# A one-core network of four layers: three of the first attention's last products are set between its maxima, its mask is added once per bank, and the mixers' kernels are made earlier, with their two buffers swapped

## The chip, the cores and the metric

The program runs on one core of a Trainium2 chip. Measured is the device time of one execution in microseconds, as the median of three runs. One more execution was profiled; all durations below are from it. The engines are TensorE (PE; its weight loads PEld), VectorE (DVE), ScalarE (ACT), GpSimd (POOL) and SyncE (SP), which issues the DMAs.

## The reference, cut to what matters

```python
x = x + _L0_conv_ref(_gn(x), ...)    # attention over 256 pixels
x = x + _L1_conv_ref(_gn(x), ...)    # the layer of the change
t = _to_tokens(x)
t = t + _L2_attn_ref(_ln_t(t), ...)  # linear attention
t = t + _L2_ffn_ref(_ln_t(t), ...)   # spectral filters over time, one of four sets is chosen
t = t + _L3_attn_ref(_ln_t(t), ...)  # attention, 16 heads, 256 tokens
t = t + _L3_ffn_ref(_ln_t(t), ...)   # router and eight experts

# inside _L1_conv_ref (b = 8 batches, t = 16 tokens that are images of 16 x 32, 16 heads)
tokens_norm = instance_norm(tokens, norm1_g, norm1_b)
k = fno_layer(tokens_norm, key_w, ...); q = fno_layer(tokens_norm, query_w, ...); v = fno_layer(tokens_norm, value_w, ...)
dprod = softmax(einsum('bhtd,bhsd->bhts', qf, kf) / scale)
attn = einsum('bhts,bhsd->bhtd', dprod, vf)
attn = instance_norm(fno_layer(attn, proj_w, ...) + tokens, attn_norm_g, attn_norm_b)
m = instance_norm(attn, norm2_g, norm2_b)
m = fno_layer(m, mixer_w1, ..., norm=..., act=gelu)
m = fno_layer(m, mixer_w2, ..., norm=...)
out = instance_norm(m, mixer_out_g, mixer_out_b) + attn
```

## The kernel before, in words

Everything is fp32 and stays in SBUF on 128 partitions: one row for each of 8 batches x 16 tokens. Each engine has a program written out by hand; they meet by named semaphores, and each engine does its instructions strictly in the order written. So the order of the work is that of the code.

The stretch of the change is the second layer, from 39 us to 137 us of the profile.

**Group norm and weights (39 to 50 us).** `group_norm(1)` goes back and forth between DVE, PE and ACT. Behind it PE spreads the value weights over the rows (L963, banks 2, 3, 5, 6), ACT copies them into `x2` to `x5` (L696), and PE runs three dummy products (`idle_early`, L855) until DVE has the normed tokens (`tn_ready`). ACT then takes the exponential of four numbers (L700), from which POOL picks one of the four filter sets by a chain of small instructions up to `choose` (L573).

**Keys, queries, spectra (50 to 84 us).** PE makes spectra of the tokens, and of their heads (`xheads`, L985), and the keys and queries (L1004). DVE meanwhile weighs the heads' spectra for the values. There are eight units; for units 0 to 3 (`weighed`) and for the half of units 4 to 7 that crosses real and imaginary parts (`turned`) this is done first, then the other half of units 4 to 7 in place (`own_product`, L1506, four instructions of 128x1024). Each adds one to the semaphore `weighed`, which counts to 8. The products read the weights in `x2` to `x5`. `turned[0]` and `turned[1]` lie in the buffer `fwd`.

**Scores and softmax (83 to 97 us).** For each of 16 heads PE adds a mask (L1015) and the scores (L1016) into a quarter of banks 4 to 7, four heads to a bank (`s1_ps`). DVE takes maxima out of each bank (L1536), the row maximum, the difference (L1539); ACT the exponential (L729); DVE sum, reciprocal and product (L1543, `prob_ready`). PE transposes the result (L1044), DVE sets it out as `pT` (L1548), and PE applies it to the eight weighed units (L1054), which ends with `attn_spec_ps`.

**Mixers' kernels.** PE makes both mixers' kernels by a product of `kernel_w` with `inv` (L1022), ACT copies the result four times into `kernels` (L726), and SP writes it to DRAM (L439), makes 32 shifted copies there (L443), and reads two matrices of 1 MB back, four DMAs each (L455). In this kernel the first mixer's matrix goes to `fwd`, once `attn_spec_ps` is there, and the second mixer's to `x2` to `x5`, once `weighed` is 8. SP waits for both in its own order.

**Filters of the later layer.** When `weighed` is 8 and the scores are done, POOL zeroes the 128x4096 tile `mdiag` (L578, written in the arena of keys and queries) and makes `phis` (L582 to L584). ACT then copies the chosen filters onto the diagonals of `mdiag` (L735, four copies) ahead of its copy of the attention's result (L738, `attn_spec`). PE's first filter product (L1037) stands right behind L1054 and waits for `phi_ready` and `mdiag_ready`; behind it come the transposes of the attention's result (L1064), the way back from the spectrum (L1070), more filter products, and the two mixers (L1083, n = 0 and 1), each of which waits for its matrix. `keep_clock` (L875) are dummy products that PE runs while it has nothing to wait for.

Of the kernel before, what the change touches and what calls it, by code (L numbers as in the profile page):

```python
# [6 lines left out]
P = 128  # L7
B, TT, HH, C = 8, 16, 16, 32
N = TT * HH
IH, IW = HH, C  # L10
# [223 lines left out]
ALU = mybir.AluOpType  # L234
ACT = mybir.ActivationFunctionType
AX_X = mybir.AxisListType.X
# [28 lines left out]
def build(nc, dram, widths, out):  # L265
    ctx = ExitStack()
    with ctx:
# [18 lines left out]
        ps = ctx.enter_context(nc.psum_tensor("ps", [P, 8, 512], F32))  # L286
# [92 lines left out]


        kernel_w, kernels = sb("kernel_w", P, 4, 2), sb("kernels", 2, 2 * IH, 2 * IW)
        mixer_matrix = ([fwd[:, c, :] for c in range(4)], [t[:, :] for t in (x2, x3, x4, x5)])
        bn6, mv, aff = sb("bn6", P, 6), sb("mv", P, 2), sb("aff", P, 7)

        zeo = tile2(0, 2 * PIX).rearrange("p (h a c) -> p h a c", a=2, c=C)
# [36 lines left out]
        def _(sp):  # L422
# [22 lines left out]
            for n in range(2):  # L445
                if n:

                    sp.wait_ge(sem("weighed"), B)
                else:

                    sp.wait_ge(sem("attn_spec_ps"), 1)
                for c in range(4):
                    first = dram["shifted"][n, :, 4 * c + 1:4 * c + 1 + IH, :].rearrange("w r k -> w (r k)")
                    rows = bass.AP(first.tensor, first.offset, [[IW, 4], *first.ap])
                    sp.dma_start(mixer_matrix[n][c], rows).then_inc(sem(f"mix_in{n}"), 16)  # L455
# [172 lines left out]
        def _(act):  # L628
# [64 lines left out]
            for kind in range(4):  # L693
                act.wait_ge(sem("w_ps"), kind + 1)
                for half in range(2):
                    ins = nc.scalar.copy((w_own, w_other)[kind // 2][half][:, kind % 2 * NPAIR:(kind % 2 + 1) * NPAIR],  # L696
                                         ps[:, KIND_BANKS[kind], half * NPAIR:(half + 1) * NPAIR])
                ins.then_inc(sem("w_ready"), 1)
            act.wait_ge(sem("pick_max"), 1)
            nc.scalar.activation(pick[:, 8:12], pick[:, 4:8], ACT.Exp).then_inc(sem("pick_exp"), 1)  # L700
            act.wait_ge(sem("xkq_ready"), 1)
# [17 lines left out]
            for g in range(4):  # L719
                act.wait_ge(sem("q_ps"), g + 1)  # L720
                nc.scalar.activation(qsb[:, 4 * g:4 * g + 4, :].rearrange("p h n -> p (h n)"), ps[:, g, :], ACT.Copy,
                                     scale=float(QH * QW) ** -0.5).then_inc(sem("q_ready"), 1)
            act.wait_ge(sem("kernel_ps"), 1)
            for down in range(2):
                for across in range(2):
                    nc.scalar.copy(kernels[:, down * IH:(down + 1) * IH, across * IW:(across + 1) * IW],  # L726
                                   ps[0:2, 2, :].rearrange("p (h w) -> p h w", w=IW)).then_inc(sem("kernels"), 1)
            act.wait_ge(sem("s1_less_max"), 1)
            nc.scalar.activation(pc[:, :, :], pc[:, :, :], ACT.Exp).then_inc(sem("prob_exp"), 1)  # L729

# [118 lines left out]
        def _(pe):  # L849
            mm, tp = nc.tensor.matmul, nc.tensor.transpose  # L850

            def idle_early(bank, times, wide=4 * P):

                for _ in range(times):
                    mm(ps[:, bank, 0:wide], ident, x0[:, 0:wide], start=True, stop=True)  # L855
# [104 lines left out]
            for kind in range(4):  # L960
# [1 line left out]
                    at = (2 * kind + half) * P  # L962
                    ins = mm(ps[:, KIND_BANKS[kind], half * NPAIR:(half + 1) * NPAIR], u_rows[:, at:at + P], uT, start=True, stop=True)  # L963
                ins.then_inc(sem("w_ps"), 1)
            idle_early(1, 3)
            pe.wait_ge(sem("tn_ready"), 1)
            turn4(0, lambda c: norm[:, c * P:(c + 1) * P])
            idle_early(1, 1)
# [15 lines left out]
            def onto_heads(b, r):  # L984
                return mm(ps[:, SPECTRA_BANKS[b], :], batch_rows[:, b * P:(b + 1) * P], xtok[:, r], start=(r == 0), stop=(r == 1))  # L985

            pe.wait_ge(sem("xtok_high"), 1)
            for b in range(B - 1):
                onto_heads(b, 0)
# [17 lines left out]
            for g in range(4):  # L1007
                pe.wait_ge(sem("k_ready"), g + 1)
                pe.wait_ge(sem("q_ready"), g + 1)

                if g == 0:
                    pe.wait_ge(sem("uT_high"), 2)
                for h in range(4 * g, 4 * g + 4):
                    at = ps[:, 4 + g, (h % 4) * P:(h % 4 + 1) * P]
                    mm(at, mask1[:, 0, :], mask1[:, 1, :], start=True, stop=False)  # L1015
                    ins = mm(at, qsb[:, h, :], ksb[:, h, :], start=False, stop=True)  # L1016
                ins.then_inc(sem("s1_ps"), 1)

            pe.wait_ge(sem("kernel_w"), 1)
            pe.wait_ge(sem("inv_in"), 16)  # L1020
            for c in range(4):
                ins = mm(ps[0:2, 2, :], kernel_w[:, c, :], inv[:, c, :], start=(c == 0), stop=(c == 3))  # L1022
            ins.then_inc(sem("kernel_ps"), 1)

            pe.wait_ge(sem("mphi_in"), 16)
            pe.wait_ge(sem("choose_ready"), 1)
# [10 lines left out]
                        ins = mm(ps[:, 4 + i % 4, (e % 2) * N:(e % 2 + 1) * N], mdiag[:, e, :], phis[:, :], start=True, stop=True)  # L1037
                    ins.then_inc(sem("hker_ps"), 1)

            keep_clock(3, 2)  # L1040
            keep_clock(3, 1, N)
            pe.wait_ge(sem("prob_ready"), 1)
            for half in range(2):
                ins = tp(ps[:, 4, half * P:(half + 1) * P], pc[:, 8 * half:8 * half + 8, :].rearrange("p h t -> p (h t)"), ident)  # L1044
# [293 lines left out]
        def _(dve):  # L1338
# [183 lines left out]
            dve.wait_ge(sem("weighed"), 4)  # L1522
            for n in range(5, B):
                other_product(n, turned[n - 4]).then_inc(sem("turned_products"), 1)
            for n in range(4, B):
                dve.wait_ge(sem("turned_products"), n - 3)
                own_product(n, two(n)).then_inc(sem("weighed"), 1)

            dve.wait_ge(sem("u_ready"), 1)
            link(V.tensor_reduce(dc_bias[:, 0:1], dc_tmp[:, :], AX_X, ALU.add))  # L1530
            link(V.tensor_scalar(dc_bias[:, 1:2], dc_bias[:, 0:1], col["proj_skip_b"], col["dc_row"], ALU.add, ALU.mult))
            for g in range(4):

                r = slice(4 * g, 4 * g + 4)
                dve.wait_ge(sem("s1_ps"), g + 1)
                link(V.tensor_reduce(pc[:, r, :], ps[:, 4 + g, :].rearrange("p (h b t) -> p h t b", h=4, t=TT), AX_X, ALU.max))  # L1536
            over_t = lambda t: t[:, :].unsqueeze(2).to_broadcast([P, HEADS1, TT])
            link(V.tensor_reduce(negmax1[:, :], pc[:, :, :], AX_X, ALU.max, negate=True))
            V.tensor_tensor(pc[:, :, :], pc[:, :, :], over_t(negmax1), ALU.add).then_inc(sem("s1_less_max"), 1)  # L1539
            dve.wait_ge(sem("prob_exp"), 1)  # L1540
            link(V.tensor_reduce(rowsum1[:, :], pc[:, :, :], AX_X, ALU.add))
            link(V.reciprocal(recip1[:, :], rowsum1[:, :]))
            V.tensor_tensor(pc[:, :, :], pc[:, :, :], over_t(recip1), ALU.mult).then_inc(sem("prob_ready"), 1)  # L1543
            dve.wait_ge(sem("zeroed"), 1)
            dve.wait_ge(sem("probT_ps"), 1)
            for odd in range(2):

                ins = V.tensor_copy(pT[:, :, odd, :].rearrange("p a (q u t) -> p a q u t", u=2, t=TT)[:, :, :, odd, :],  # L1548
                                    ps[:, 4, 0:2 * P].rearrange("p (a q u t) -> p a q u t", a=2, u=2, t=TT)[:, :, :, odd, :])
            ins.then_inc(sem("probT"), 1)  # L1550
            dve.wait_ge(sem("specT_ps"), 1)
            V.tensor_copy(spec[:, 1, :], ps[:, 2, P:2 * P])
            V.tensor_scalar(spec[:, 0, :], ps[:, 2, 0:P], dc_bias[:, 1:2], None, ALU.add).then_inc(sem("specT_dve"), 1)
# [253 lines left out]
```

## Time and profile before

| | us |
|---|---|
| three runs, median (lowest to highest) | 387.5 (386.91 to 387.88) |
| the profiled execution | 387.65 |
| its span, from the first to the last instruction | 385.9 |
| PE, DVE, ACT, POOL busy in the span | 350.5, 257.4, 177.1, 85.8 |

The profiled execution is 0.15 us above the median, and 1.75 us of its time lie outside the span. PE is busy 91% of the span, but that includes the dummy products, so the share says little; waits in the chain that ended last say more. Times in rows are from the start of the span.

### The profile page before, as it was taken

To read this page: it belongs to the slowest core of one execution; us is meant where nothing else is said; L and a number is where in the kernel's file an instruction comes from. 1 tells how busy PE (TensorE), PEld (TensorE's weight loads), DVE (VectorE), ACT (ScalarE), POOL (GpSimd) and SP (SyncE) were. 2 spreads that over 40 slices of the span, in tenths; PEclk is the share of its full clock that TensorE was granted. 3 is DMA by queue.
4 is the path that set the end of the run, shared out by engine and by line. 5 is a ranking of instruction groups with operands and counts; after the bars stand their busy time and mean duration, and the time that the engine had idled before them with its cause. 6 is when DMAs were issued, how large, how long until landed. Compare 5 with 4: busy or idle time off the path is not lost.

```text
span 385.9 us, 7425 instructions
## 1 busy us (share of the span) xinstructions
PE 350.5 (91%) x3005; PEld 203.4 (53%) x3005; DVE 257.4 (67%) x509; ACT 177.1 (46%) x368; POOL 85.8 (22%) x166
## 2 busy tenths in 40 slices
PE   4689689999998999899999999999999999998890
PEld 2464345464464556446957465555555555553480
DVE  4785759997143482800052778989899898964867
ACT  2575339413464241000024076776767767665221
POOL 4874088007020010000000001112111121124306
PEclk9957999999999999999989999999999999999986
DMA  7900000000222000000000000000000000000000
GB/s 246 392 1 3 0 1 2 0 0 2 37 94 101 16 2 4 0 0 2 0 0 2 2 3 2 2 2 3 2 2 2 3 3 2 2 3 0 0 2 27
DMA packets 5045, 9.26 MB, mean 24 GB/s; under 512 B 2322, under 2 KB 2962, under 8 KB 4626
## 3 DMA queue, kind: packets, MB, share of 16 engines
q1 hardware_dynamic: 5012, 8.79, 6.4%
q8 instruction: 24, 0.39, 0.4%
q14 instruction: 9, 0.07, 0.1%
HBM read 8.51 MB, written 0.54 MB: 23 GB/s over the span
## 4 chain that ended last, share of the span: by engine, by line
PE 68%; DVE 14%; DMA 4%; POOL 4%; ACT 3%; SPq 3%; issue 2%; POOLq 0%; DVEq 0%; ACTq 0%
PE ps L1196 18%; PE ps L1217 9%; PE ps L1169 8%; PE ps L1004 5%; PE ps L875 5%; DMA x<-mix_shifted 4%; PE ps L1208 3%; SPq L455 3%; PE ps L1202 2%; PE ps L1190 2%; POOL arena L623 2%; PE ps L1054 1%; DVE wT L1428 1%; PE ps L1228 1%; ACT arena L744 1%
## 5 line engine op out<-in xcount | busy, mean ns | idle before, releaser
L1658 DVE TENSOR_REDUCE negm<-ps 128x2 f32<-128x512 f32 x128 | 85.7, 676 | 18.5 <-PE ps L1196 17.3
L800 ACT ACTIVATE probT<-ps 128x512 f32<-128x512 f32 x128 | 69.5, 594 | 39.8 <-PE ps L1202 39.8
L1202 PE MATMUL ps<-zmax,wq 32*128 32x256 f32 x512 | 75.7, 400 | 0.0
L1196 PE MATMUL ps<-wq,zr 32*128 32x256 f32 x512 | 75.4, 400 | 0.0
L1196 PEld LDWEIGHTS ps<-wq,zr 32*128 32x128 f32 x512 | 47.4, 184 | 27.6 <-DVE negm L1658 14.9
L875 PE MATMUL ps<-inv,pack_c 128*128 128x512 f32 (+2 forms) x112 | 50.3, 571 | 0.9 <-DVE stat L1397 0.9
L607 POOL TENSOR_TENSOR o<-raw,recipT 128x256 f32<-128x256 f32 x32 | 23.5, 735 | 122.2 <-DVE recipT L1680 101.7
L1202 PEld LDWEIGHTS ps<-zmax,wq 32*128 32x128 f32 x512 | 47.9, 184 | 2.2 <-issue 1.2
L1217 PE MATMUL ps<-probT,zp 128*32 128x256 f32 x512 | 40.5, 389 | 0.8 <-ACT raw L806 0.8
L875 PEld LDWEIGHTS ps<-inv,pack_c 128*128 128x128 f32 x112 | 19.7, 195 | 19.9 <-issue 17.8
L1169 PE MATMUL ps<-u,arena 128*128 128x512 f32 (+42 forms) x128 | 29.9, 395 | 0.3 <-DVE u L1636 0.3
L1169 PEld LDWEIGHTS ps<-u,arena 128*128 128x128 f32 x128 | 20.9, 190 | 10.0 <-issue 5.5
L1639 DVE TENSOR_TENSOR sq<-ps,span 128x512 f32<-128x512 f32 x1 | 0.7, 691 | 31.8 <-PE ps L868 31.8
L744 ACT COPY arena<-ps 128x512 f32<-128x512 f32 x16 | 14.9, 1081 | 14.7 <-PE ps L1037 14.7
L1004 PE MATMUL ps<-arena,kq_inv 128*128 128x512 f32 x48 | 20.8, 594 | 0.3 <-issue 0.3
L1217 PEld LDWEIGHTS ps<-probT,zp 128*32 128x32 f32 x512 | 11.0, 108 | 13.5 <-issue 9.3
L1668 DVE STREAM_TRANSPOSE sumsT<-raw 128x256 f32<-128x256 f32 x32 | 13.9, 435 | 4.5 <-ACT raw L806 4.5
L601 POOL MEMSET zp<- 128x16 f32 x1 | 0.1, 128 | 71.9 <-ACT zp L816 71.9
L793 ACT ACTIVATE wq<-ps,pack_c 128x512 f32<-128x512 f32 x16 | 11.1, 691 | 10.8 <-PE ps L1190 10.8
L777 ACT COPY c<-ps 128x512 f32<-128x512 f32 x1 | 0.6, 587 | 33.5 <-PE ps L1169 33.5
L1004 PEld LDWEIGHTS ps<-arena,kq_inv 128*128 128x128 f32 x48 | 9.0, 190 | 11.7 <-issue 11.3
L639 ACT ACTIVATE root<-stat 128x16 f32<-128x16 f32 (+1 forms) x6 | 1.3, 220 | 29.7 <-DVE stat L1397 17.7
(330 smaller groups left out, 586.5 us busy)
## 6 DMA issues: line engine op xcount, KB each, us to landing
pack_p<-in_p SPq DMA_DIRECT2D x1, 1372.5 KB, 10.8
fwd<-in_fwd SPq DMA_DIRECT2D x1, 1024.0 KB, 8.7
inv<-in_inv SPq DMA_DIRECT2D x1, 1024.0 KB, 13.2
fwd<-mix_shifted SPq DMA_DIRECT2D x4, 256.0 KB
x<-mix_shifted SPq DMA_DIRECT2D x4, 256.0 KB
kq_fwd<-in_kq_fwd SPq DMA_DIRECT2D x1, 768.0 KB, 6.5
mphi<-in_mphi SPq DMA_DIRECT2D x1, 512.0 KB, 11.4
pack_c<-in_c SPq DMA_DIRECT2D x1, 351.5 KB, 4.7
```

What stands on the lines that cost most here:

```text
L455: sp.dma_start(mixer_matrix[n][c], rows).then_inc(sem(f"mix_in{n}"), 16)
L607: tt(o3[:, q % 8, :], raw3[:, q % 4, :], recipT[:, q % 2, :], ALU.mult).then_inc(sem("o3"), 1)
L744: nc.scalar.copy(hker[:, :, :].rearrange("p l e -> p e l")[:, 2 * i:2 * i + 2, :], ps[:, 4 + i % 4, :].rearrange("p (e l) -> p e l", e=2)) ...
L800: nc.scalar.activation(probT3[:, h % 8, :], ps[:, 3 + h % 3, :], ACT.Exp, scale=float(C) ** -0.5).then_inc(sem("exp3"), 1)
L875: mm(ps[:, bank, 0:wide], ident, inv[:, 0, 0:wide], start=True, stop=True)
L1004: ins = mm(ps[:, bank + g, :], kq_inv[:, m, :], product[:, 4 * g:4 * g + 4, :].rearrange("p h n -> p (h n)"), start=(product is first), st ...
L1169: ins = mm(ps[:, 2, :].rearrange("p (b n) -> p b n", b=B)[:, :, m:nb], hker[:, 4 * m:4 * m + 4, :].rearrange("p l e -> p (l e)"), u4[:, :, ...
L1196: return mm(ps[:, h % 3, t * N:(t + 1) * N], zr[r, q // 4 * N + t * P:q // 4 * N + (t + 1) * P], wq[r, q % 8, :], start=True, stop=True, t ...
L1202: return mm(ps[:, 3 + h % 3, c * N:(c + 1) * N], wq[r, q % 8, c * P:(c + 1) * P], zmax3[r, q % 2, :], start=True, stop=True, tile_position ...
L1217: ins = mm(ps[32 * j:32 * j + 32, 7, 0:N], zp[:, q // 4 * 2 + c, :], probT3[:, (4 * q + j) % 8, c * N:(c + 1) * N], start=(c == 0), stop=( ...
L1658: V.tensor_reduce(negm[:, h // 4 % 2, :, 32 * (h % 4)], ps[:, h % 3, :].rearrange("p (t n) -> p t n", t=2), AX_X, ALU.max, negate=True).th ...
L1668: V.transpose(sumsT[:, :], raw3[:, q % 4, :]).then_inc(sem("sumsT"), 1)
```

## The change

The change has five pieces.

- The mixers' kernels are made behind the weights of the second group norm, into bank 4, in place of three dummy products; ACT's four copies move with them, ahead of the exponential for the filter sets. PE waits for the copies before the heads' spectra, which use that bank.
- The in-place half of units 4 to 7 is spread over the softmax on DVE: unit 4 ahead of the maxima, 5 behind the first maximum, 6 while ACT takes the exponential, 7 behind `prob_ready`. The two small instructions of the bias go behind `pT`.
- The mask is added by one product of 512 columns per bank in place of four of 128.
- The first mixer's matrix goes to `x2` to `x5` and the second's to `fwd`; SP waits for `weighed` first and for `attn_spec_ps` second.
- The dummy products ahead of `prob_ready` are four of 512 columns, where there were two of 512 and one of 256.

```diff
-        mixer_matrix = ([fwd[:, c, :] for c in range(4)], [t[:, :] for t in (x2, x3, x4, x5)])
+        mixer_matrix = ([t[:, :] for t in (x2, x3, x4, x5)], [fwd[:, c, :] for c in range(4)])
...
             for n in range(2):
                 if n:
+                    sp.wait_ge(sem("attn_spec_ps"), 1)
+                else:
                     sp.wait_ge(sem("weighed"), B)
-                else:
-                    sp.wait_ge(sem("attn_spec_ps"), 1)
...
+            act.wait_ge(sem("kernel_ps"), 1)
+            for down in range(2):
+                for across in range(2):
+                    nc.scalar.copy(kernels[...], ps[0:2, 4, :]...).then_inc(sem("kernels"), 1)
             act.wait_ge(sem("pick_max"), 1)
...
-            idle_early(1, 3)
+            pe.wait_ge(sem("kernel_w"), 1)
+            pe.wait_ge(sem("inv_in"), 16)
+            for c in range(4):
+                ins = mm(ps[0:2, 4, :], kernel_w[:, c, :], inv[:, c, :], start=(c == 0), stop=(c == 3))
+            ins.then_inc(sem("kernel_ps"), 1)
...
+            pe.wait_ge(sem("kernels"), 4)
             pe.wait_ge(sem("xtok_high"), 1)
...
+                mm(ps[:, 4 + g, :]..., mask1[:, 0, :], mask1[:, 1:2, :].to_broadcast([P, 4, P]), start=True, stop=False)
                 for h in range(4 * g, 4 * g + 4):
-                    mm(at, mask1[:, 0, :], mask1[:, 1, :], start=True, stop=False)
-                    ins = mm(at, qsb[:, h, :], ksb[:, h, :], start=False, stop=True)
+                    ins = mm(at, qsb[:, h, :], ksb[:, h, :], start=False, stop=(h % 4 == 3))
...
-            keep_clock(3, 2)
-            keep_clock(3, 1, N)
+            keep_clock(3, 4)
             pe.wait_ge(sem("prob_ready"), 1)
```

On DVE, from the last of the crossed products to the transposed softmax: `mdiag<-mdiag,x` is the in-place half of a unit, `pc<-ps` the maxima. Before:

```order
L1506 TENSOR_TENSOR mdiag<-mdiag,x 128x1024 x4
L1530 TENSOR_REDUCE dc_bias<-dc_tmp 128x1
L1531 TENSOR_SCALAR dc_bias<-dc_bias,pack_p,pack_c 128x1
L1536 TENSOR_REDUCE pc<-ps 128x64 x4
L1538 TENSOR_REDUCE negmax<-pc 128x16
L1539 TENSOR_TENSOR pc<-pc,negmax 128x256
L1541 TENSOR_REDUCE rowsum<-pc 128x16
L1542 RECIPROCAL recip<-rowsum 128x16
L1543 TENSOR_TENSOR pc<-pc,recip 128x256
L1548 COPY pT<-ps 128x2x4x16 x2
```

And of the change, in the same place on the same engine:

```order
L1505 TENSOR_TENSOR mdiag<-mdiag,x 128x1024
L1536 TENSOR_REDUCE pc<-ps 128x64
L1505 TENSOR_TENSOR mdiag<-mdiag,x 128x1024
L1536 TENSOR_REDUCE pc<-ps 128x64 x3
L1538 TENSOR_REDUCE negmax<-pc 128x16
L1539 TENSOR_TENSOR pc<-pc,negmax 128x256
L1505 TENSOR_TENSOR mdiag<-mdiag,x 128x1024
L1542 TENSOR_REDUCE rowsum<-pc 128x16
L1543 RECIPROCAL recip<-rowsum 128x16
L1544 TENSOR_TENSOR pc<-pc,recip 128x256
L1505 TENSOR_TENSOR mdiag<-mdiag,x 128x1024
L1550 COPY pT<-ps 128x2x4x16 x2
```

Three of the four products have moved behind the first maximum, and the last of them, which brings `weighed` to 8, stands behind the softmax. On ACT, from the copies of the weights to the first products of the keys, of before:

```order
L696 COPY x<-ps 128x256 x8
L700 ACT_TABLE_LOAD
L700 ACTIVATE pick<-pick 128x4
L706 ACTIVATE arena<-xkq,wk 128x128 x8
```

and of the change:

```order
L696 COPY x<-ps 128x256 x8
L702 COPY kernels<-ps 2x16x32 x4
L705 ACT_TABLE_LOAD
L705 ACTIVATE pick<-pick 128x4
L711 ACTIVATE arena<-xkq,wk 128x128 x8
```

The four copies of the mixers' kernels now stand ahead of the table load and of the exponential for the filter sets. On SP, the DMAs that read the matrices back, with their waits, of the change:

```order
15 L455 DMA x<-mix_shifted 128x1x512 [waits weighed,kernels_out]
16 L455 DMA x<-mix_shifted 128x1x512 x3
17 L455 DMA fwd<-mix_shifted 128x1x512 [waits attn_spec_ps]
18 L455 DMA fwd<-mix_shifted 128x1x512 x3
```

Before, those into `fwd` stood first, with the wait for `attn_spec_ps`. POOL's order has not moved: its zeroing of `mdiag` still stands behind `weighed` at 8.

## Rows read from the trace of the kernel before

**Rows 1.** The page's chain that ended last, costliest lines with shares of the span.

```profile
PE ps L1196 18%; PE ps L1217 9%; PE ps L1169 8%; PE ps L1004 5%; PE ps L875 5%; DMA x<-mix_shifted 4%; PE ps L1208 3%; SPq L455 3%; PE ps L1202 2%; PE ps L1190 2%; POOL arena L623 2%; PE ps L1054 1%; DVE wT L1428 1%; PE ps L1228 1%; ACT arena L744 1%
```

**Rows 2.** The chain in order of time, 92 to 128 us: start, us, what.

```profile
92.60 1.93 ACT kernels L726 x4
94.53 0.41 ACT pc L729
...
98.11 5.40 PE ps L1054 x48
...
113.98 13.58 DMA x<-mix_shifted
```

**Rows 3.** Timeline of the filter and mixer products: start, us, [idle before, releaser].

```profile
103.39 1.13 PE L1037 MATMUL ps<-phis,arena 128*128 128x256 f32 x4
...
103.59 2.31 SPq L455 DMA_DIRECT2D fwd<-mix_shifted  x4
...
104.36 0.60 PE L1064 MATMUL ps<-pack_c,mT 128*128 128x128 f32 x4
...
117.28 3.67 PE L1083 MATMUL ps<-fwd,mT 128*128 128x512 f32 x8 [1.24 <-DMA fwd<-mix_shifted]
...
127.69 3.67 PE L1083 MATMUL ps<-x,mT 128*128 128x512 f32 x8 [0.95 <-DMA x<-mix_shifted]
```

**Rows 4.** Timeline of DVE from the last products to pT.

```profile
83.74 4.62 DVE L1506 TENSOR_TENSOR mdiag<-mdiag,x 128x1024 f32<-128x1024 f32 x4
...
88.79 2.87 DVE L1536 TENSOR_REDUCE pc<-ps 128x64 f32<-128x512 f32 x4
...
92.15 0.43 DVE L1539 TENSOR_TENSOR pc<-pc,negmax 128x256 f32<-128x256 f32 x1
...
95.70 1.27 DVE L1543 TENSOR_TENSOR pc<-pc,recip 128x256 f32<-128x256 f32 x1
97.56 0.49 DVE L1548 COPY pT<-ps 128x128 f32<-128x128 f32 x2 [0.60 <-PE ps L1044]
```

**Rows 5.** The chain through the scores: first mask, last of 16 score products.

```profile
83.68 0.06 PE ps L1015
...
88.76 0.27 PE ps L1016 x2
```

**Rows 6.** Timeline of the group norm's end and the filter choice, 44 to 66 us.

```profile
44.88 2.74 PE L855 MATMUL ps<-x,pack_c 128*128 128x512 f32 x6
...
46.71 1.28 ACT L700 ACT_TABLE_LOAD   x1
...
49.29 0.66 PE L868 MATMUL ps<-pack_c,norm 128*128 128x128 f32 x4 [1.67 <-DVE norm L1388]
...
50.13 0.38 POOL L552 TENSOR_SCALAR pick<-pick 128x1 f32<-128x1 f32 x1 [0.34 <-ACT pick L700]
...
55.00 2.45 ACT L706 ACTIVATE arena<-xkq,wk 128x128 f32<-128x128 f32 x8 [4.98 <-DVE xkq L1481]
...
64.66 1.45 POOL L573 TENSOR_SCALAR choose<-pack_c,pick 128x128 f32<-128x128 f32 x1
```

**Rows 7.** Timeline of PE behind the scores.

```profile
88.97 3.60 PE L1022 MATMUL ps<-inv,kernel_w 128*2 128x512 f32 x8
...
92.49 1.98 PE L1028 MATMUL ps<-mphi,choose 128*128 128x512 f32 x4
```

**Rows 8.** Timeline of POOL's zeroing, its last fold and ACT's diagonal copies.

```profile
89.19 3.51 POOL L578 MEMSET arena<- 128x4096 f32 x1 [23.07 <-PE ps L1016]
...
94.83 4.07 ACT L735 COPY arena<-ps 32x1024 f32<-32x1024 f32 x4
...
95.65 1.04 POOL L588 TENSOR_TENSOR fold_k<-pack_p 128x512 f32<-128x512 f32 x1
```

**Rows 9.** Stretches: us, busy (count) of PE, PEld, DVE, ACT, POOL, PEclk, DMA share, GB/s.

```profile
25.00:30.00 5.00, 4.68 (x19) 4.29 (x20) 3.92 (x6) 3.75 (x18) 3.74 (x16) 0.50 0.00 0
...
115.00:120.00 5.00, 3.76 (x11) 1.53 (x10) 2.24 (x5) 2.20 (x3) 0.00 (x0) 1.00 0.26 102
```

More of the change, by code:

```diff
@@ L698, in _ @@
                 ins.then_inc(sem("w_ready"), 1)
+            act.wait_ge(sem("kernel_ps"), 1)
+            for down in range(2):
+                for across in range(2):
+                    nc.scalar.copy(kernels[:, down * IH:(down + 1) * IH, across * IW:(across + 1) * IW],
+                                   ps[0:2, 4, :].rearrange("p (h w) -> p h w", w=IW)).then_inc(sem("kernels"), 1)
             act.wait_ge(sem("pick_max"), 1)
@@ L722, in _ @@
                                      scale=float(QH * QW) ** -0.5).then_inc(sem("q_ready"), 1)
[L723 to L727, printed above, removed]
             act.wait_ge(sem("s1_less_max"), 1)
@@ L1012, in _ @@
                     pe.wait_ge(sem("uT_high"), 2)
+                mm(ps[:, 4 + g, :].rearrange("p (h n) -> p h n", h=4), mask1[:, 0, :], mask1[:, 1:2, :].to_broadcast([P, 4, P]),
+                   start=True, stop=False)
                 for h in range(4 * g, 4 * g + 4):
                     at = ps[:, 4 + g, (h % 4) * P:(h % 4 + 1) * P]
-                    mm(at, mask1[:, 0, :], mask1[:, 1, :], start=True, stop=False)
-                    ins = mm(at, qsb[:, h, :], ksb[:, h, :], start=False, stop=True)
+                    ins = mm(at, qsb[:, h, :], ksb[:, h, :], start=False, stop=(h % 4 == 3))
                 ins.then_inc(sem("s1_ps"), 1)
[L1019 to L1023, printed above, removed]
             pe.wait_ge(sem("mphi_in"), 16)
@@ L1524, in _, with own_straight @@
                 other_product(n, turned[n - 4]).then_inc(sem("turned_products"), 1)
-            for n in range(4, B):
+            def own_straight(n):
                 dve.wait_ge(sem("turned_products"), n - 3)
                 own_product(n, two(n)).then_inc(sem("weighed"), 1)
-            dve.wait_ge(sem("u_ready"), 1)
-            link(V.tensor_reduce(dc_bias[:, 0:1], dc_tmp[:, :], AX_X, ALU.add))
-            link(V.tensor_scalar(dc_bias[:, 1:2], dc_bias[:, 0:1], col["proj_skip_b"], col["dc_row"], ALU.add, ALU.mult))
+            own_straight(4)
             for g in range(4):
                 r = slice(4 * g, 4 * g + 4)
+                if g == 1:
+                    own_straight(5)
                 dve.wait_ge(sem("s1_ps"), g + 1)
@@ L1539, in _ @@
             V.tensor_tensor(pc[:, :, :], pc[:, :, :], over_t(negmax1), ALU.add).then_inc(sem("s1_less_max"), 1)
+            own_straight(6)
             dve.wait_ge(sem("prob_exp"), 1)
@@ L1543, in _ @@
             V.tensor_tensor(pc[:, :, :], pc[:, :, :], over_t(recip1), ALU.mult).then_inc(sem("prob_ready"), 1)
+            own_straight(7)
             dve.wait_ge(sem("zeroed"), 1)
@@ L1550, in _ @@
             ins.then_inc(sem("probT"), 1)
+            dve.wait_ge(sem("u_ready"), 1)
+            link(V.tensor_reduce(dc_bias[:, 0:1], dc_tmp[:, :], AX_X, ALU.add))
+            link(V.tensor_scalar(dc_bias[:, 1:2], dc_bias[:, 0:1], col["proj_skip_b"], col["dc_row"], ALU.add, ALU.mult))
             dve.wait_ge(sem("specT_ps"), 1)
```

## The prediction

> **What bounds the kernel now.** I read the page's chain first. It is mostly PE, but 4% of the span hangs on the DMA that brings a mixer's matrix into `x2` to `x5`, and 3% on SP issuing it [rows 1]. That is 27 us of 385.9, and the reader should not take it for what can be won: a chain follows the last releaser, and another chain may run just beside it. What was really lost is PE's wait. The timeline shows 1.24 us ahead of the first mixer and 0.95 us ahead of the second [rows 3]; 2.19 us in all. The transfers start when `attn_spec_ps` comes, at 103.5 us, because the first matrix goes into a buffer that the attention reads. From there the first is usable 13.7 us later (117.28 - 103.59) and the second 24.0 us later (113.98 + 13.58 = 127.56) [rows 2, 3].
>
> So the second question is what sets `attn_spec_ps`, and the chain in order of time answers it. ACT makes its four kernel copies from 92.60 and only then the softmax's exponential at 94.53, though DVE had the differences at 92.58; the attention's products follow from 98.11 to 103.51 [rows 2, 4]. Ahead of that, DVE does the in-place half of four units (83.74 to 88.36, 1.155 us each) and the bias before it looks at the first bank of scores at 88.79 [rows 4], although PE did the 16 heads from 83.68 to 89.03, 1.34 us a bank [rows 5]. DVE, and then ACT, are what PE waits for.
>
> **The kernels made early.** The four products last 3.60 us [rows 7] and take the place of 2.74 us of dummies that begin at 44.88 [rows 6]. They end at about 48.5, and PE then waited until 49.29 for the normed tokens; the 0.9 us lie in that wait of 1.67 us. If the cover were gone they would cost 0.9. On ACT the copies (2.0 us) run from 48.5 to 50.5, then the table load of 1.28 us, so the exponential for the filter sets ends near 52.0 where it ended at 50.02 (55.00 - 4.98) [rows 6]. Queued behind it on ACT are the key products, which stood idle for 4.98 us on DVE and so lose nothing. POOL's chain up to `choose` starts 2 us later than 50.13; it ended at 66.11 [rows 6], and its first reader on PE is the filter choice at 92.49 [rows 7], so even 5 us would be hidden. The DMAs to DRAM and the shifted copies then run from 50.5 on a queue with nothing in it until 94. In the old place, PE loses 3.60 us of work that lay ahead of a wait, worth nothing by itself; ACT loses 1.93 us that stood on the path [rows 2].
>
> **The new order on DVE.** I replay it with the durations of [rows 4]. Unit 4 from 83.74 to 84.9; a maximum costs 0.72 (2.87 / 4); first maximum to 85.6, unit 5 to 86.8, two more maxima to 88.25. The last waits for PE. The mask by bank replaces 16 times 0.06 us by four products of four times the columns; by columns that is no gain, but 16 weight loads become four. Bounds: nothing saved (scores end at 89.04), or all of 0.06 x 12 (88.3). I take 88.8, a third of it. So the last maximum ends at 89.55, the row maximum and difference (0.92 from 91.66 to 92.58) at 90.5, the exponential at 90.95. Unit 6 runs under it and beyond, to 91.65: 0.7 us on the path. Sum and reciprocal take 0.76 (94.94 to 95.70).
>
> The product took 1.27 us, where the difference, of the same shape, took 0.43 [rows 4]. POOL's fold ran from 95.65 to 96.69 [rows 8], just across its start. In the new order POOL stands still then, so I take 0.43: 92.85, with 93.7 as the other bound. `prob_ready` so comes 4.1 us earlier than 96.97. By the Trainium skill, SBUF — State Buffer, section "Who interferes with whom", a VectorE instruction with both inputs in SBUF is blocked by a GpSimd instruction that reads SBUF and began first, not by one that only writes. The trace agrees for this pair (1.27 against 0.43); without the rule the sum would take 1.27, and be 0.84 us later.
>
> Unit 7 then runs to 94.0. That is when `weighed` reaches 8; before it was 88.36. The bias (0.4 us) lies under the attention's products.
>
> **What is late next.** Two things are queued behind `weighed` at 8. PE's own path: scores to 88.8, filter choice 1.98 [rows 7], four dummies 3.65 (three took 2.74 [rows 6]) to 94.4. So the dummies hold the transposes 1.5 us beyond `prob_ready`. Transposes and `pT` take 1.14 (96.97 to 98.11), the products 5.40 [rows 2]: `attn_spec_ps` at 100.9, which is 2.6 us earlier.
>
> But POOL's zeroing also waits for `weighed`, and it began 5 us before the softmax was done and now begins behind it. It starts 0.15 us after its release (89.04 to 89.19), lasts 3.51, and ACT's diagonal copies last 4.07 [rows 8]: 94.15, 97.66, 101.75. PE's first filter product and, behind it, the transposes of the attention's result wait for these copies, and so does ACT's copy of that result, which stands behind them. The filter product began at 103.39 [rows 3] and will begin at 101.8. So the gain here is 1.6 us, and PE stands 0.9 us behind the attention's products, a wait that before did not exist. Its cover, an early `weighed`, is gone.
>
> **The buffers.** The first matrix is now asked for at 94.0. With the same 13.7 and 24.0 us the two land at 107.7 and 118.0. The first mixer would begin at 117.28 - 1.24 - 1.6 = 114.45 and the second at 127.69 - 2.19 - 1.6 = 123.9, so both have some 6 us to spare, and both waits go.
>
> **The sum.** 1.6 + 1.24 + 0.95 = 3.8 us. Everything behind the second mixer hangs on it and moves as it is. From the profiled execution, 387.65 - 3.8 = 383.85. The median before is 0.15 lower, so I forecast 383.7. From the bounds: with the scores at 89.04 it is 0.25 less, with 88.3 0.5 more; a product of 1.27 costs 0.84. That makes 383.2 to 384.8.
>
> **The rivals.**
>
> *The zeroing does not hold PE.* If it and the copies end by 100.9, PE's own path counts: 2.6 + 2.19 = 4.8, 382.7. It needs 0.9 us out of two fixed durations, 7.6 us together, or `weighed` that much earlier. Nothing in the rows shows that. 8%.
>
> *POOL's late choice holds DVE.* It moves 2 us later, so some six of its small instructions fall among DVE's weighings instead of ahead of them. If each held DVE for its own 0.38 us [rows 6], `weighed` would come 2.3 us later and with it all but 0.1 of that at the mixers: gain 1.5, 386.0. Against it: in the one case of before, `choose` (64.66, 1.45 us, among the weighings) [rows 6] was what stretched, being made to wait. By the same section of the Trainium skill, whichever of the two began first holds the other, so both outcomes are open. 12%.
>
> *The second matrix is late all the same.* If the transfers, now under the attention and the zeroing, need 30 us and not 24, the second wait stays: 384.7. 5%.
>
> *PE falls to half its clock.* The new gap lies right ahead of products that are all on the path: 0.97 (filter), 0.6, 3.6 and twice 3.67 to the end of the second mixer, more than 12 us. From 25 to 30 us PE was granted 0.50 although busy for 4.68 of 5 us, that is 1.2 GHz and not 2.4 [rows 9]. So a fall can last. If it lasted over that whole stretch, it would double the 12 us: 384 + 12 = 396; from 4 us of full-speed path work at half rate on, the change would be slower than before. Against it: from 115 to 120 us PE stood 1.24 us in one gap and kept 1.00 [rows 9]. 6% for slower by it, 4% for a short fall that eats most of the gain (some 386.7).
>
> **How the numbers follow.** The forecast has 65%. Faster by over 0.3% (1.16 us, about what a measurement of this kernel can tell from no change, as its runs lie 0.97 us apart) are the forecast, the first and third rivals and nearly all of the second: 0.88. Within 0.3%: the rest of the second and the short fall, 0.06. Slower: 0.06. The range reaches past the first rival and the bounds above, and stops a little short of the second: 382.3 to 385.6.
>
> **What would show it.** Right: `kernels` copied near 50 us; the exponential less than 0.1 us behind the difference; the product near 0.43 us; POOL's zeroing from about 94 and ACT's diagonal copies to 101.8; PE's wait ahead of L1037 of about 1 us with these copies as its releaser; no wait on a DMA ahead of either mixer; PEclk 1.00 from 85 to 140 us. Wrong: DVE's in-place products above 1.2 us or unit 4 starting later than 83.8, a matrix landing after 123, or a stretch at 0.50 behind 100 us.

## The result and the profile after

The changed kernel took **381.88 us** (four executions, 381.60 to 382.51) against 387.31 us before (386.91 to 387.88); the ratio is 0.9861, with a 95% interval of 0.9845 to 0.9876. That is 5.4 us less. The forecast was 383.7 us with a range of 382.3 to 385.6 us, so the direction was right and the gain too small. The profiled execution took 382.02 us, its span 380.2 us.

The page's chain by engine, of the changed kernel:

```profile
PE 75%; DVE 14%; ACT 5%; POOL 3%; issue 2%; DMA 1%; DVEq 0%; POOLq 0%; ACTq 0%
```

DMA and SP's issuing, 7% in [rows 1], are down to 1%. The mixers' kernels, in the timeline of the changed kernel:

```profile
43.87 3.60 PE L968 MATMUL ps<-inv,kernel_w 128*2 128x512 f32 x8
...
48.19 0.66 PE L868 MATMUL ps<-pack_c,norm 128*128 128x128 f32 x4 [0.73 <-DVE norm L1387]
...
47.50 2.00 ACT L702 COPY kernels<-ps 2x512 f32<-2x512 f32 x4 [1.91 <-PE ps L968]
...
50.81 0.21 ACT L705 ACTIVATE pick<-pick 128x4 f32<-128x4 f32 x1
53.91 2.45 ACT L711 ACTIVATE arena<-xkq,wk 128x128 f32<-128x128 f32 x8 [2.89 <-DVE xkq L1480]
```

PE still waits 0.73 us for the norm and ACT 2.89 us for the keys' products, so the products and copies hide where they are now [rows 6]. The chain through the scores (start, us, what):

```profile
82.61 0.23 PE ps L1018
82.84 0.89 PE ps L1022 x8
...
85.97 0.23 PE ps L1018
86.20 0.91 PE ps L1022 x8
```

A bank takes 1.12 us where it took 1.34. The mask costs as much as four masks did (0.23 against 4 x 0.06), but a head's product takes 0.22 us where it took 0.27 [rows 5]. Then softmax, zeroing and filter, in the timeline:

```profile
82.56 1.22 DVE L1505 TENSOR_TENSOR mdiag<-mdiag,x 128x1024 f32<-128x1024 f32 x1
...
87.20 0.69 DVE L1536 TENSOR_REDUCE pc<-ps 128x64 f32<-128x512 f32 x1 [0.16 <-PE ps L1022]
...
88.38 0.43 DVE L1539 TENSOR_TENSOR pc<-pc,negmax 128x256 f32<-128x256 f32 x1
88.84 0.42 ACT L729 ACTIVATE pc<-pc 128x256 f32<-128x256 f32 x1 [5.60 <-DVE pc L1539]
...
90.59 0.42 DVE L1544 TENSOR_TENSOR pc<-pc,recip 128x256 f32<-128x256 f32 x1
90.94 1.22 DVE L1505 TENSOR_TENSOR mdiag<-mdiag,x 128x1024 f32<-128x1024 f32 x1
...
92.26 3.51 POOL L578 MEMSET arena<- 128x4096 f32 x1 [18.94 <-DVE mdiag L1505]
...
93.12 1.92 PE L1053 MATMUL ps<-arena,pT 128*32 128x512 f32 x16 [0.21 <-DVE pT L1550]
...
95.81 4.09 ACT L735 COPY arena<-ps 32x1024 f32<-32x1024 f32 x4 [6.55 <-POOL arena L578]
...
100.04 1.10 PE L1037 MATMUL ps<-phis,arena 128*128 128x256 f32 x4 [1.56 <-ACT arena L735]
...
112.75 3.70 PE L1082 MATMUL ps<-x,mT 128*128 128x512 f32 x8
...
122.24 3.70 PE L1082 MATMUL ps<-fwd,mT 128*128 128x512 f32 x8
```

The order is the one forecast: exponential right behind the difference, product in 0.42 us, unit 7, then POOL's zeroing, ACT's copies, and PE waiting 1.56 us for them ahead of the first filter product. Neither mixer waits for a DMA [rows 3, 4, 8].

**Two profiles are not aligned.** Ahead of the first instruction that the change touches, the changed kernel is already 1.1 us early: the variance product of the second group norm (L864) starts at 42.50 us, before at 43.60. So I cut every profile in three: the start of L864, from there to the second mixer, and from there to the end of the span. Here are all the profiles, those of the experiments below too (us):

| kernel | L864 starts | to first filter product | to second mixer | from there to the end |
|---|---|---|---|---|
| before, four profiles | 43.60, 42.14, 42.24, 42.23 | 59.76 to 59.79 | 83.97 to 84.26 | 258.2, 257.8, 257.8, 259.7 |
| changed, two profiles | 42.50, 42.01 | 57.54, 57.52 | 79.74, 79.72 | 258.0, 258.3 |
| mask_per_head | 41.97 | 58.39 | 80.60 | 259.7 |
| dve_old | 42.32 | 57.03 | 79.20 | 258.0 |
| no_swap | 42.95 | 57.54 | 80.29 | 258.0 |
| kernels_late | 42.00 | 60.66 | 82.86 | 258.0 |
| masks_only | 43.30 | 58.31 | 82.71 | 257.8 |
| kernels_only | 42.95 | 57.20 | 81.39 | 258.2 |
| zero_early | 43.09 | 55.86 | 78.10 | 259.7 |
| zero_best | 42.96 | 54.94 | 77.17 | 257.9 |
| before_fill | 43.56 | 59.78 | 83.86 | 258.2 |
| after_fill | 43.21 | 57.54 | 79.76 | 258.0 |
| zero_early_fill | 42.70 | 55.87 | 78.10 | 257.8 |
| zero_best_fill | 43.37 | 54.91 | 77.15 | 258.2 |

The middle columns repeat within 0.03 us for the filter and 0.3 us for the second mixer; the outer ones scatter, whatever the kernel. What the change does between these instructions is in the middle: **4.3 us** (84.0 to 79.7), where the forecast's sum is 3.8 and the medians differ by 5.4.

### The profile page after: what moved, and what is told of

Same layout as the page of the kernel before. It is cut to its first block, busy times and chain, and to the rows that moved or that the text cites. A ratio compares the mean times of both kernels' runs of the same rounds, so it can differ in the third digit from the quotient of the medians.

```text
span 380.2 us, 7394 instructions
## 1 busy us (share of the span) xinstructions
PE 345.7 (91%) x2989; PEld 199.8 (53%) x2989; DVE 255.4 (67%) x509; ACT 177.0 (47%) x368; POOL 92.2 (24%) x166
## 4 chain that ended last, share of the span: by engine, by line
PE 75%; DVE 14%; ACT 5%; POOL 3%; issue 2%; DMA 1%; DVEq 0%; POOLq 0%; ACTq 0%
PE ps L1195 18%; PE ps L1216 9%; PE ps L1168 8%; PE ps L875 7%; PE ps L1009 5%; PE ps L1207 3%; PE ps L1037 2%; PE ps L1201 2%; ACT arena L744 2%; PE ps L1082 2%; PE ps L1189 2%; PE ps L855 2%; POOL arena L623 2%; DVE wT L1427 1%; PE ps L1227 1%
## 5 line engine op out<-in xcount | busy, mean ns | idle before, releaser
L875 PE MATMUL ps<-inv,pack_c 128*128 128x512 f32 (+2 forms) x114 | 52.1, 579 | 0.9 <-DVE stat L1396 0.9
L1037 PE MATMUL ps<-phis,arena 128*128 128x256 f32 x64 | 14.7, 380 | 1.6 <-ACT arena L735 1.6
```

## The experiments

My theory: the mechanism is as forecast, the scores gain more than I took, and the 1.1 us at 42 us is scatter. The rival: the change itself causes the early lead.

### One part undone

**mask_per_head**: 16 masks again.

```diff
-mm(ps[:, 4 + g, :]..., mask1[:, 0, :], mask1[:, 1:2, :].to_broadcast([P, 4, P]), start=True, stop=False)
 for h in range(4 * g, 4 * g + 4):
+    mm(at, mask1[:, 0, :], mask1[:, 1, :], start=True, stop=False)
```

> The changed kernel with one mask product per head again (16 instead of 4). Theory A (the scores are quicker by about 0.75 us through the masks, where the forecast took 0.24, and all of it reaches PE through the last maximum, unit 7, POOL's zeroing and ACT's copies): the scores' end, the zeroing and PE's first filter product each move back by 0.7 to 0.8 us, and the time is 382.6 us. Theory B (the masks are worth the third that the forecast took): 382.1 us. On the 1.1 us by which the changed kernel was ahead at 42.5 us (start of L864), in code that the change leaves alone: theory S (it is scatter from one execution to the next) expects L864 anywhere between 42.4 and 43.7 us, theory C (the change causes it) 42.5 us here.

Measured: 383.19 us (0.9892, 0.9871 to 0.9913). To the first filter product it is 0.86 us longer: theory A. In the chain through the scores a head's product takes 0.27 us again and each mask 0.06. The median is 1.3 us longer, 0.6 more than theory A said; the profiled execution carries 1.7 us in its tail (below), whether the others do is not shown. L864 stood at 41.97 us, not at C's 42.5, but also below the range that S gave.

**dve_old**: the bias and units 4 to 7 ahead of the maxima.

```diff
-own_straight(4)
+for n in range(4, B):
+    own_straight(n)      # and own_straight(5), (6), (7) below are gone; dc_bias moves up
```

> The changed kernel with DVE's old order (bias and all four in-place products ahead of the maxima). Theory A (with the zeroing now behind unit 7, the new order's gain on the softmax is given back at POOL and ACT): units 4 to 7 end near 87.2 us, the maxima near 90.5, the product near 93.1 to 93.9, the attention's products near 99.5 to 100.3; POOL's zeroing and ACT's copies end by 96 and no longer count; PE's first filter product stands at 99.6 to 100.4 against 100.04, and the time is 381.5 to 382.3 us, no change. Rival B (the new order is a main source of the gain): the 2 us or more by which the softmax comes earlier are lost, about 384 us. L864: 42.4 to 43.7 us by theory S (scatter), 42.5 by theory C (the change).

Measured: 381.52 us (0.9861, 0.9835 to 0.9888), no slower than the whole change. Its timeline:

```profile
82.44 4.63 DVE L1505 TENSOR_TENSOR mdiag<-mdiag,x 128x1024 f32<-128x1024 f32 x4
...
87.18 3.51 POOL L578 MEMSET arena<- 128x4096 f32 x1 [10.41 <-DVE mdiag L1505]
...
91.62 4.07 ACT L735 COPY arena<-ps 32x1024 f32<-32x1024 f32 x4
...
92.49 0.43 DVE L1545 TENSOR_TENSOR pc<-pc,recip 128x256 f32<-128x256 f32 x1
...
99.35 1.13 PE L1037 MATMUL ps<-phis,arena 128*128 128x256 f32 x4
```

The product starts 1.9 us later than with the new order, but the zeroing starts 5.1 us earlier and nothing holds the filter: PE reaches it 0.5 us sooner. Theory A: with the other parts in place, the new order on DVE is worth nothing, because it moves the eighth unit, and so the zeroing, behind the softmax. Where the zeroing does not wait for that unit (zero_early, below), the new order does pay: 55.86 us from L864 to the filter, against 57.03 here.

**no_swap**: the buffers and SP's two waits swapped back.

```diff
-mixer_matrix = ([t[:, :] for t in (x2, x3, x4, x5)], [fwd[:, c, :] for c in range(4)])
+mixer_matrix = ([fwd[:, c, :] for c in range(4)], [t[:, :] for t in (x2, x3, x4, x5)])
```

> The changed kernel with the mixers' buffers and the two waits of SP swapped back: the first matrix is asked for when the attention's products are done. Theory A (these products now end 1.6 us ahead of the first filter product, so the transfer has that much cover): first matrix usable at 98.5 + 13.7 = 112.2 us, ahead of the first mixer at 112.75; second at 98.5 + 24.0 = 122.5 against 122.24; one wait of 0.3 us at most, 381.9 to 382.2 us. Rival B (the swap is worth the two waits that it removed, 2.19 us): 384.1 us.

Measured: 382.74 us (0.9877, 0.9854 to 0.9900). In its timeline the mixers begin so:

```profile
113.20 3.70 PE L1082 MATMUL ps<-fwd,mT 128*128 128x512 f32 x8
...
123.24 3.67 PE L1082 MATMUL ps<-x,mT 128*128 128x512 f32 x8 [0.54 <-DMA x<-mix_shifted]
```

One wait of 0.54 us comes back, not two of 2.19. Nearer to A (0.3) than to B. Most of the two waits goes without the swap, since the attention's products, on which the transfers wait, now end 1.6 us ahead of the filter.

**kernels_late**: the kernels' products and ACT's copies back in their old places, the three dummies too.

```diff
-# PE, group norm: the four products into bank 4     ACT: the four copies ahead of pick_exp
+idle_early(1, 3)
...
+# PE: the four products into bank 2, behind the scores
+# ACT: the four copies, ahead of the softmax's exponential
```

> The changed kernel with the mixers' kernels made where they were, behind the scores on PE and ahead of the softmax's exponential on ACT (and the three dummies of the second group norm back). Theory A (replayed from the profile of the changed kernel): the kernels' products end at 90.7 us, ACT's copies at 92.6, the exponential starts there instead of at 88.84, unit 7 ends near 95.5, POOL's zeroing near 99.2, ACT's diagonal copies near 103.3, PE's first filter product near 103.4 (100.04 with them early): 385.3 us. Rival B (only ACT's 1.9 us of copies count): 383.8 us. L864: 42.4 to 43.7 us by theory S (scatter), 42.5 by theory C (the change).

Measured: 385.39 us (0.9957, 0.9940 to 0.9973). In its timeline:

```profile
90.11 2.01 ACT L726 COPY kernels<-ps 2x512 f32<-2x512 f32 x4 [7.42 <-PE ps L1023]
92.03 0.41 ACT L729 ACTIVATE pc<-pc 128x256 f32<-128x256 f32 x1
...
94.88 3.51 POOL L578 MEMSET arena<- 128x4096 f32 x1 [30.38 <-DVE mdiag L1505]
...
102.66 1.10 PE L1037 MATMUL ps<-phis,arena 128*128 128x256 f32 x4 [1.01 <-ACT arena L735]
```

3.1 us longer to the filter, which is theory A. L864 at 42.00 is earlier than either theory said.

### One part alone

**masks_only** and **kernels_only**: the kernel before with that part of the change alone, the edits above for mask_per_head and kernels_late turned round:

```diff
+mm(ps[:, 4 + g, :]..., mask1[:, 1:2, :].to_broadcast([P, 4, P]), start=True, stop=False)   # masks_only
...
-idle_early(1, 3)                                                                        # kernels_only
+for c in range(4): ins = mm(ps[0:2, 4, :], kernel_w[:, c, :], inv[:, c, :], ...)
```

> The kernel before with nothing changed but one mask product for each bank of scores. Theory A (worth 0.85 us wherever PE's scores are waited for): the scores end 0.85 us earlier, the mixers' kernels behind them too, ACT's copies and the exponential, which wait for these, start 0.85 us earlier, and the two waits on the DMA stay: from L864 to the second mixer 83.2 us (84.0 without), 386.4 us. Theory B (the third that the forecast took): 83.8 us, 387.0 us.

Measured: 384.54 us (0.9932, 0.9916 to 0.9948), and 1.48 us to the filter, more than A's 0.85. The stage to the second mixer is 1.3 us shorter, the median 2.7 (387.28 before, in the same session), where A had forecast 386.4 us. Most of the rest at the filter is DVE's product:

```profile
94.53 0.42 DVE L1544 TENSOR_TENSOR pc<-pc,recip 128x256 f32<-128x256 f32 x1
94.63 1.22 POOL L588 TENSOR_TENSOR fold_k<-pack_p 128x512 f32<-128x512 f32 x1
```

With the scores 0.85 us earlier, DVE's product starts just ahead of POOL's fold, takes 0.42 us instead of 1.27, and the fold takes 1.22 instead of 1.04: of this pair, who begins first holds the other [rows 4, 8]. By the Trainium skill, SBUF — State Buffer, section "Who interferes with whom", that is the rule for a VectorE instruction with two inputs in SBUF beside a GpSimd instruction that reads it; here the trace agrees from both sides. Of the 0.85 us that the product gains, some 0.2 are lost again: from its end to `pT` it is 0.83 us, before 0.59.

> The kernel before with nothing changed but the mixers' kernels, made at the second group norm. Theory A (ACT's copies are all that stood on the path, the rest of DVE's order and both waits on the DMA stay): the exponential right behind the difference, 1.9 us earlier, product 1.27 or 0.43 us: 1.9 to 2.7 us earlier at the first filter product, from L864 to the second mixer 81.3 to 82.1 us (84.0 without), 384.7 to 385.5 us. Rival B (worth as much alone as its undoing costs in the changed kernel, 3.1 us from L864 to PE's first filter product): 80.9 us, 384.3 us.

Measured: 385.29 us (0.9946, 0.9925 to 0.9967), 2.6 us to the filter: theory A, with the product at 0.65 us. Alone, the early kernels are worth 2.6 us and in the whole 3.1.

### Scatter or change

> The kernel before, unchanged, profiled once more. Theory S (where the stretch of half clock near 20 to 34 us begins and ends, and with it the start of L864, scatters from one execution to the next): L864 need not come at 43.60 us again; a start below 43.0 us, where kernels with the change stood (41.97 to 42.95), speaks for S. Theory C (the change makes this early stretch shorter): 43.4 to 43.8 us again.

> The changed kernel, unchanged, once more, profiled and timed. Its median should lie within 0.6 us of 381.9; from the start of L864 to the second mixer it should take 79.7 us again (122.24 - 42.50), against 84.1 us before, whenever L864 starts. Theory S: L864 anywhere between 41.9 and 43.7 us; theory C: 42.5 us or less.

> The kernel before, unchanged, profiled a third time. Theory S (the start of L864 and the time behind the second mixer scatter from one execution to the next): L864 between 41.9 and 43.7 us, the stretch from there to the second mixer 84.0 us (84.09 and 83.97 so far), the stretch from the second mixer to the end 257.8 to 259.9 us. Theory C (the change shortens the stretches that it doesn't touch): the first of these above 43.0 or the last above 258.5, each time.

> The kernel before, unchanged, profiled a fourth time; as for the third: by theory S L864 between 41.9 and 43.7 us, 84.0 us from there to the second mixer, 257.8 to 259.9 us behind it; by theory C above 43.0 or above 258.5 us.

Measured: before again 385.72, 385.88 and 387.97 us, the changed kernel again 381.78 us (0.9869, 0.9847 to 0.9890). L864 starts, of before again and of the changed kernel:

```profile
42.14 0.41 PE L864 MATMUL ps<-stat,pack_c 128*128 128x32 f32 x2 [1.18 <-DVE stat L1354]
```

```profile
42.50 0.41 PE L864 MATMUL ps<-stat,pack_c 128*128 128x32 f32 x2 [1.17 <-DVE stat L1353]
```

The kernel before starts L864 at 42.1 to 42.2 us three times out of four, and kernels with parts of the change stand as late as 43.37. So theory C, as a fixed lead, has fallen, and the 1.1 us between the first two profiles is scatter. The tail of 259.7 us in the fourth profile of before is found in two kernels with the change too. My base, the first profile of before, was the odd one at L864, but not in its time: 387.65 us is near the median of its kernel, and the two of 385.72 and 385.88 are among its fastest. Whether the change makes the late starts and long tails rarer is not settled by this.

### The zeroing set free

**zero_early** takes the wait for the eighth unit from POOL. **zero_best** besides lets PE reach the transposes sooner and copies `pT` ahead of unit 7.

```diff
-pool.wait_ge(sem("weighed"), B)
 pool.wait_ge(sem("s1_ps"), 4)
...
-keep_clock(3, 4)                      # zero_best from here on
+keep_clock(3, 2)
+keep_clock(3, 1, N)
...
-pe.wait_ge(sem("weighed"), B)         # ahead of all attention products
+pe.wait_ge(sem("weighed"), 4)         # and B ahead of those that read units 4 to 7; own_straight(7) moves behind pT
```

> The changed kernel in which POOL zeroes its tile as soon as the scores are done, without waiting for the eighth weighed unit (the tile lies where the keys and queries were, which the scores were the last to read). Theory A (the zeroing and ACT's copies behind it hold PE for the 1.56 us that its wait shows): the zeroing runs from 87.3 to 90.8 us, ACT's copies from 90.9 to 95.0, PE goes from the attention's products straight to the first filter product, 1.6 to 1.7 us earlier, and the mixers with it: 380.2 us. Rival B (POOL's small instructions, which then lie beside units 6 and 7 on DVE, hold these for their 2.1 us, and with them the attention's products): 381.5 us or more.

Measured: 382.71 us (0.9890, 0.9869 to 0.9911), no faster than the change. Theory A's 380.2 us was missed by 2.5 us, and the time lies where rival B had it. The timeline says otherwise of its stage, and where the gain went:

```profile
87.77 3.51 POOL L577 MEMSET arena<- 128x4096 f32 x1 [10.23 <-PE ps L1021]
...
91.49 1.22 DVE L1504 TENSOR_TENSOR mdiag<-mdiag,x 128x1024 f32<-128x1024 f32 x1
92.07 1.12 POOL L582 TENSOR_TENSOR phis<-pack_p,pack_c 128x256 f32<-128x256 f32 x1
...
98.95 1.13 PE L1036 MATMUL ps<-phis,arena 128*128 128x256 f32 x4
...
132.44 8.83 PE L874 MATMUL ps<-inv,pack_c 128*128 128x512 f32 x16
```

PE reaches the filter 1.67 us sooner and without a wait: theory A, so the zeroing did hold PE. Unit 7 is not held (1.22 us, though POOL's small `pick` began 0.12 us ahead of it, at 91.37); POOL is (1.12 us instead of 0.64). But the sixteen dummies at 132 us take 8.83 us, in the changed kernel 7.13. The granted clock (last but two of the columns) falls there, here in stretches of 2 us:

```profile
130.00:132.00 2.00, 1.61 (x97) 1.51 (x96) 1.93 (x3) 1.88 (x3) 0.52 (x1) 1.00 0.03 8
132.00:134.00 2.00, 2.00 (x44) 1.14 (x41) 1.61 (x5) 1.06 (x3) 0.00 (x0) 0.74 0.00 0
134.00:136.00 2.00, 2.00 (x4) 0.87 (x3) 1.83 (x6) 0.00 (x0) 0.00 (x0) 0.50 0.03 8
```

> As the run with the early zeroing, and besides: two and a half dummies on PE ahead of the transposes instead of four, pT copied on DVE ahead of unit 7, and PE waiting for the eighth unit only ahead of the products that read it. Theory A (the dummies held the transposes 1.05 us beyond the softmax): the transposes at 91.05, the attention's products from 92.1 instead of 93.12, the first filter product near 97.3, another 1.05 us less than with the early zeroing alone: 379.2 us. Rival B (a wait for unit 7, which then starts near 92 and ends near 93.2, ahead of the second group of products): no more than 0.5 us better than the early zeroing alone, 379.7 us or more.

Measured: 380.68 us (0.9833, 0.9808 to 0.9857). By its stage it is theory A again, 0.9 us less to the filter than zero_early for the three edits together; its time is 1.5 us above A's 379.2 and in B's range:

```profile
91.52 0.44 PE L1043 MATMUL ps<-pack_c,pc 128*128 128x128 f32 x2
...
92.07 0.49 DVE L1551 COPY pT<-ps 128x128 f32<-128x128 f32 x2 [0.60 <-PE ps L1043]
92.47 1.22 DVE L1507 TENSOR_TENSOR mdiag<-mdiag,x 128x1024 f32<-128x1024 f32 x1
...
97.90 1.13 PE L1036 MATMUL ps<-phis,arena 128*128 128x256 f32 x4
```

### The short waits ahead of the dummies

Three of the first fourteen profiles have the half-clock stretch there (mask_per_head, zero_early, one of before), and all three have 259.7 us in the last column. Ahead of it PE waits twice for ACT, in zero_early 0.41 and 0.39 us:

```profile
119.68 0.65 PE L867 MATMUL ps<-pack_c,mixers 128*128 128x128 f32 x4 [0.41 <-ACT mixers L752]
...
130.45 0.75 PE L1092 MATMUL ps<-pack_p 16*32 16x32 f32 x64 [0.39 <-ACT arena L743]
```

The eleven others have waits of this length too, and 7.13 us. Four kernels fill both waits with a dummy:

```diff
-keep_clock(0, 1); keep_clock(0, 1, N)
+keep_clock(0, 2)                      # ahead of the second mixer's transposes
...
 keep_clock(0, 1)
+keep_clock(0, 1, N)                   # ahead of the wait for the last filters
```

> The kernel before with one more 256-column dummy at each of two places on PE: ahead of the transposes of the second mixer's input and ahead of the wait for the last of the filter's copies, each in a wait of 0.4 us. Theory G (these waits let the clock fall at the sixteen dummies in part of the executions, and this is what lifts the median of before): sixteen dummies in 7.13 us, median near 386.2 us, a good microsecond below the kernel before. Rival (the waits have nothing to do with it): 387.3 us, as before.

> The changed kernel with the same two dummies. Its executions lie near the sum of their shortest stretches already, so by either theory the time is 381.8 us, at most 0.1 us more for the part of a dummy that doesn't fit the wait; with the run of the kernel before that has them, by theory G the two differ by 4.3 to 4.6 us, by the rival by 5.4.

> The changed kernel with the early zeroing and the same two dummies. Without them it measured 382.71 us, though its stretch to the second mixer was 1.6 us shorter than the changed kernel's; 1.70 us went on the sixteen dummies. Theory G: sixteen dummies in 7.13 us and a median near 380.5 us. Rival: 382.7 us.

> The fastest kernel so far (early zeroing, two and a half dummies ahead of the transposes, pT ahead of unit 7; 380.68 us) with the same two dummies. Theory G: 379.3 us, near the sum of the shortest stretches (42.1 + 77.2 + 257.9 + 1.8 = 379.0). Rival: 380.7 us.

Measured: before_fill 386.64 us (0.9986, 0.9972 to 1.0001), after_fill 382.51 (0.9878, 0.9859 to 0.9898), zero_early_fill **380.69** (0.9834, 0.9815 to 0.9853), zero_best_fill **379.48** (0.9802, 0.9782 to 0.9823). The same stretches of zero_early_fill, and its dummies in the timeline:

```profile
130.00:132.00 2.00, 2.00 (x129) 1.85 (x128) 1.90 (x4) 1.50 (x3) 0.53 (x1) 1.00 0.03 8
132.00:134.00 2.00, 2.00 (x34) 1.00 (x8) 1.61 (x5) 1.06 (x3) 0.00 (x0) 1.00 0.00 0
134.00:136.00 2.00, 2.00 (x6) 0.83 (x5) 1.86 (x6) 0.00 (x0) 0.00 (x0) 1.00 0.03 8
```

```profile
132.06 7.13 PE L874 MATMUL ps<-inv,pack_c 128*128 128x512 f32 x16
```

For zero_early theory G holds: the waits filled, the dummies take 7.13 us and the time falls by 2.0 us, intervals apart. All four profiles have 7.13, which alone proves little, as eleven of fourteen had it without the fill. For before the fall of some 0.5 us is in the direction of G, but its interval reaches no change. The changed kernel with the fill missed its expectation: 382.51 us is 0.6 us more than without, where 0.1 was allowed, and its L864 stands at 43.21. So the 4.1 us by which before and changed kernel differ with the waits filled come as much from this rise as from the fall of before, and do not speak for G. zero_best_fill is the fastest version, 7.7 us below the kernel before.

## Why the prediction came out too high

- **What bounds the kernel**: right. PE's two waits were the loss, and the attention's end set them.
- **Kernels made early**: right. Hidden on PE and ACT, the exponential 0.03 us behind the difference, 3.1 us when undone.
- **Scores: the first step that failed, on size.** I took a third of 0.72 us, 0.24, from the time of the masks. The scores gained 0.88 us (four banks of 1.12 for 1.34), more than my upper bound, because I priced only the masks removed, and that time did not go (0.23 us a bank against 0.24). What became shorter was each head's product, 0.27 to 0.22 us, once no mask stands between two heads. Undoing it costs 0.86 us: 0.6 us more than the 0.24 in my sum. That covers the 0.5 us between 3.8 and the 4.3 us that the stage shows. The masks differ from the products around them in their weights and in their number format (fp32r, not fp32); which of the two costs the 0.05 us was not tried.
- **DVE's order, product at 0.43**: right in the order and in the product's 0.42. Against the start of L864, unit 7 ended 0.7 us ahead of the forecast, 0.6 of it from the scores. One of my signs of being wrong was met: the in-place products took 1.22 us, above the 1.2 that I had set. But the sign was set wrongly. I had 1.155 us from the group's 4.62 over four, whose records overlap; each record of that group is 1.22 us long in the kernel before too.
- **What is late next**: right. The zeroing and ACT's copies hold the filter; PE waited 1.56 us where I said 0.9, since the attention's products came 1.3 us earlier still: 0.6 by the scores, the rest because I added up filter choice and dummies (5.6 us from the scores' end to the transposes) where they overlap and took 5.0. I called it a gain of 1.6 us. What I did not work out is that DVE's old order would have done as well with the rest in place.
- **The buffers**: both waits go, as said, but I credited the swap with 2.19 us; taking it back costs 0.55.
- **From the sum to a time: the second step that failed.** I took everything outside the stage to move "as it is", at no cost and no gain, and gave the range only the unknown costs. With the stage's 4.3 us and the 387.31 us now measured for before, the sum gives 383.0, which is inside the range; the measured 381.88 is 1.1 us below that. So the larger part of the miss lies outside the stage. The base was not at fault by its time (0.3 us above the median), but it shows where the 1.1 us can lie: it started L864 1.4 us later than three other executions of the same kernel. Executions of before lay between 385.58 and 388.68 us, the eight of the changed kernel between 381.36 and 382.51. The lowest differ by 4.2 us, like the stage; the medians by 5.4. A range with 1 us of that scatter to either side would have held 381.88.
- **The rivals**: the zeroing held PE. DVE's weighings were not held by POOL (unit 4 starts 1.18 us earlier than before, with L864 1.10 us earlier); POOL was the one to wait, `choose` taking 2.52 us where it took 1.45. The prediction speaks of one such case in before, but three of POOL's instructions ahead of it had stretched as well, to 2.20, 2.13 and 4.44 us. The second matrix was in time, and the granted clock from 85 to 140 us was 1.00 in the changed kernel's profile.

What stays open: the 1.1 us outside the stage. As an estimate, add the earliest start of L864 (42.0), each kernel's own stage, the shortest tail (257.8) and 1.8 us outside the span: the median of before lies 1.7 us above that sum, that of the changed kernel 0.5, and the others between 0.2 (masks_only) and 3.0 (zero_early). Whether the change makes the long executions rarer, or its eight executions were lucky, is not shown; the five with the fill lie 1.2 above. The dummies' half clock is one cause that was shown, for zero_early; where L864's start, 42.0 to 43.6 us, comes from was not tried. Nor was the longer row of dummies, the fifth piece, taken back by itself.

## What to carry to other kernels

Take a change's price from a stretch between two instructions that it leaves alone, over two or three profiles of the same kernel, and not from the difference of two spans; and say how much the rest of the time scatters before giving a range. When a change brings a chain forward, list everything that waits on what it moves to the end: a zeroing that needed only the scores, kept behind the last unit, gave the gain back. Price each part by undoing it in the whole (here 0.9, -0.5, 0.6 and 3.1 us): the two parts tried alone gave 1.5 us instead of 0.9 and 2.6 instead of 3.1.

## What was not expected of the hardware

- A score product between masks took 0.27 us, behind its own kind 0.22 us, with the mask of a bank at 0.23 us either way.
- Two waits of 0.4 us on PE came ahead of 1.7 us lost at half clock (1.2 GHz) in some executions and not in others; with both filled, the sixteen dummies took 7.13 us in all four profiles, as they did in eleven of fourteen without.
